# A graph network's node stage: the fourth normalisation's scale and offset taken from the third one's statistics

### What does this kernel compute?

```python
h  = layernorm(x + out + x @ Wskip.T + bskip, ln1_g, ln1_b)      # first
f  = leaky_relu(h @ W1.T + b1, 0.01) @ W2.T + b2
y  = layernorm(h + f, ln2_g, ln2_b)                              # second
x1 = layernorm(x + y)                                            # third, eps 1e-5
h1 = relu(layernorm(x1) * gamma + beta)                          # fourth, eps 1e-5
xl, xr = h1 @ W_l + b_l, h1 @ W_r + b_r                          # h1's norm is kept too
```

### What does the change do?

The fourth normalisation no longer takes its own statistics. Its input x1 has the mean 0 and the variance v / (v + eps), with v the third's variance, so that both normalisations together are (y3 - mean) / sqrt(v (1 + eps) + eps^2). ScalarE takes that root from the third's variance, right behind the third's own root; VectorE makes the scale `rstd4` and the offset `nbias4` for block s-5, in two tiles each, and ScalarE applies them in step s+1 to y3 instead of x1. VectorE's `bn_stats` and `bn_aggr` for the fourth go. GpSimd, before it writes y3, waits for the fourth normalisation of two blocks ago, and ScalarE's third normalisation loses that wait.

```diff
+        epssq = sb("epssq", [P, 1])
...
+        b.rstd4 = [sb(f"b_rstd4_{k}", [P, LANES]) for k in range(2)]
+        b.nbias4 = [sb(f"b_nbias4_{k}", [P, LANES]) for k in range(2)]
...
                     if since(g, 2):
                         eng.wait_ge(b.ln[2].applied, total(back(g, 2), LANES))
+                        eng.wait_ge(b.ln[3].applied, total(back(g, 2), LANES))
...
-                g = back(s, 6)
-                if active(g):
-                    eng.wait_ge(b.ln[2].applied, total(g, LANES))
-                    statistics(eng, b.ln[3], b.x1[parity(g)], g)
...
-                    aggregate(eng, b.ln[3], g)
...
                 g = back(s, 5)
                 if active(g):
+                    if since(g, 1):
+                        eng.wait_ge(b.ln[3].root, total(back(g, 1), 1))
+                        eng.wait_ge(b.ln[3].ready, total(back(g, 1), 2))
                     aggregate(eng, b.ln[2], g)
...
-                    reciprocals(eng, b.ln[3], g)
...
                     reciprocals(eng, b.ln[2], g)
+                    if since(g, 2):
+                        eng.wait_ge(b.ln[3].applied, total(back(g, 2), LANES))
+                    eng.wait_ge(b.ln[3].root, total(g, 1))
+                    eng.reciprocal(b.rstd4[parity(g)][:, :], b.ln[3].sd[:, :]).then_inc(b.ln[3].ready, 1)
...
-                    offsets(eng, b.ln[3], g)
...
                     offsets(eng, b.ln[2], g)
+                    eng.wait_ge(b.ln[3].ready, part(g, 2, 1))
+                    eng.scalar_tensor_tensor(out=b.nbias4[parity(g)][:, :], in0=b.ln[2].mv[:, :, 0], scalar=-1.0, in1=b.rstd4[parity(g)][:, :],
+                                             op0=ALU.mult, op1=ALU.mult).then_inc(b.ln[3].ready, 1)
...
                     root(eng, b.ln[2], g)
-                g = back(s, 6)
-                if active(g):
-                    root(eng, b.ln[3], g)
+                    if since(g, 1):
+                        eng.wait_ge(b.ln[3].ready, total(back(g, 1), 2))
+                    eng.activation(b.ln[3].sd[:, :], b.ln[2].mv[:, :, 1], ACT.Sqrt, bias=epssq[:, 0:1], scale=1.0 + EPS).then_inc(b.ln[3].root, 1)
...
-                    normalise(eng, b.ln[3], b.x1[parity(g)], b.z4, g)
+                    eng.wait_ge(b.ln[3].ready, total(g, 2))
+                    for j in range(LANES):
+                        q = slice(j * P, (j + 1) * P)
+                        eng.activation(b.z4[:, q], b.y3[parity(g)][:, q], ACT.Identity,
+                                       bias=b.nbias4[parity(g)][:, j:j + 1], scale=b.rstd4[parity(g)][:, j:j + 1]).then_inc(b.ln[3].applied, 1)
...
                         eng.wait_ge(b.x1_out[k], slot(back(g, 2), 16))
-                        eng.wait_ge(b.ln[3].applied, total(back(g, 2), LANES))
```

More of the change, by code:

```diff
@@ L30 @@
 EA0, ONE = 32, 64
-N_MEMSETS, N_PREP, SOFT, N_FIX = 20, 23, 10, 27
+N_MEMSETS, N_PREP, SOFT, N_FIX = 21, 23, 10, 27
 MC, EC, DC = 20, 21, 42
@@ L710, in _ @@
             eng.memset(epsc[:, :], EPS).then_inc(memset_done, 1)
+            eng.memset(epssq[:, :], EPS * EPS).then_inc(memset_done, 1)
             for k in range(2):
```

### What does the profiler show before the change?

How to read it: one execution, slowest core, us unless ns; L and a number is a source line. 1 busy time by engine, 2 the same in 40 slices (tenths; PEclk the granted TensorE clock), 3 DMA queues, 4 the chain that set the end, 5 groups by cost and what they waited for, 6 DMA issues and landing times. The chain is left out here.

```text
span 4038.8 us, 64773 instructions
## 1 busy us (share of the span) xinstructions
PE 1809.0 (45%) x9058; PEld 1362.1 (34%) x9058; DVE 3209.9 (79%) x13546; ACT 2272.3 (56%) x6967; POOL 2915.6 (72%) x2850
## 2 busy tenths in 40 slices
PE   5888888888698999989970000000000000000000
PEld 4766777777466666666650000000000000000000
DVE  5777777777698999989967888888888677777777
ACT  1333322333399999999963333333333476666676
POOL 5777777777477777777737777777777577777775
PEclk9999999999799999999975555555555555555555
DMA  3444444444344444444433444444444344444443
GB/s 93 135 137 137 137 137 136 136 134 135 109 150 157 149 157 157 157 152 154 155 114 112 129 127 126 130 131 122 130 131 126 96 127 118 123 120 125 119 121 109
DMA packets 267310, 530.44 MB, mean 131 GB/s; under 512 B 60381, under 2 KB 62881, under 8 KB 266929
## 3 DMA queue, kind: packets, MB, share of 16 engines
q1 hardware_dynamic: 191521, 370.97, 26.7%
q0 software_dynamic: 75408, 156.24, 15.4%
HBM read 318.76 MB, written 208.20 MB: 130 GB/s over the span
## 5 line engine op out<-in xcount | busy, mean ns | idle before, releaser
L611 POOL DMA_INDIRECT arena<-xl_d,srcs x392 | 390.8, 997 | 147.2 <-issue 119.3
L699 ACT ACTIVATE arena<-arena,b_ln_nbias,b_ln_rstd 128x128 f32<-128x128 f32 x1176 | 473.1, 492 | 18.0 <-DVE b_ln_nbias L687 18.0
L611 POOL DMA_INDIRECT arena<-xr_d,dsts x392 | 392.6, 1002 | 119.4 <-issue 79.5
L547 POOL DMA_INDIRECT arena<-in_x,srcs x392 | 375.5, 958 | 142.5 <-issue 141.9
L641 POOL DMA_INDIRECT arena<-gat_d,a_lasti x392 | 397.2, 1013 | 110.2 <-issue 94.1
L552 POOL DMA_INDIRECT arena<-in_x,dsts x392 | 384.6, 981 | 119.5 <-issue 97.2
L1565 PE MATMUL bank<-c_fixm,onesq 128*128 128x128 f32 x8 | 2.0, 438 | 1040.0 <-DVE c_fixt L1121 1040.0
L580 POOL DMA_INDIRECT arena<-agg_d,a_lasti x392 | 373.9, 954 | 118.6 <-issue 101.6
L1447 PE MATMUL bank<-ident,arena 128*128 128x128 f32 x1568 | 266.2, 296 | 208.6 <-DMA arena<-in_x,srcs 143.2
L1565 PEld LDWEIGHTS bank<-c_fixm,onesq 128*128 128x128 f32 x8 | 1.8, 327 | 1040.1 <-issue 1040.1
L760 DVE CUSTOM_DVE_ANT_0 arena<-bank,arena 128x129 f32<-128x129 f32 x784 | 196.8, 288 | 192.9 <-PE bank L1467 165.0
(11 more groups left out here) (204 smaller groups left out, 6841.3 us busy)
## 6 DMA issues: line engine op xcount, KB each, us to landing
state_d<-arena SPq DMA_DIRECT2D x98, 520.0 KB
arena<-xl_d SPq DMA_DIRECT2D x196, 256.0 KB, 2.8
gat_d<-arena SPq DMA_DIRECT2D x98, 272.0 KB, 2.6
agg_d<-arena SPq DMA_DIRECT2D x98, 256.0 KB
arena<-in_xT SPq DMA_DIRECT2D x98, 256.0 KB
arena<-in_x SPq DMA_DIRECT2D x98, 256.0 KB
x_d<-arena SPq DMA_DIRECT2D x98, 256.0 KB
xl_d<-arena SPq DMA_DIRECT2D x98, 256.0 KB
```

Source lines behind the costliest of these rows:

```text
L547: eng.indirect_dma_start(a.xs[ring(s, GATHERED)][:, j * P:(j + 1) * P], None, t["x"][:, :], bass.IndirectOffsetOnAxis(ap=srcs[:, at_col + ...
L611: eng.indirect_dma_start(buf[ring(s, GATHERED)][:, j * P:(j + 1) * P], None, tab[:, :], bass.IndirectOffsetOnAxis(ap=col[:, at_col + j:at_ ...
L699: eng.activation(dst[:, j * P:(j + 1) * P], src[:, j * P:(j + 1) * P], ACT.Identity, bias=ln.nbias[:, j:j + 1], scale=ln.rstd[:, j:j + 1]) ...
```

### What were the times without the change?

| | |
|---|---|
| time, median of 3 runs | 4041.8 us (4038.01 to 4044.09) |
| profiled execution, its own time | 4040.63 us |
| its span | 4038.8 us |
| mean granted TensorE clock | 0.734 |

### What did the forecast say?

ScalarE bounds the first node stage at 9.89 us a step; only the loop's return gains, eleven passes, 20 to 32 us, lower end taken: 4041.8 - 20 = 4022 us, range 4011 to 4036.

### Faster or slower?

New time over old: 1.0036, so close to no change.

| | before | after |
|---|---|---|
| time, median (lowest to highest) | 4042.21 us (4037.36 to 4044.09, 6 runs) | 4054.99 us (4053.36 to 4059.19, 6 runs) |
| ratio after / before | | 1.0036, 95% interval 1.0023 to 1.0049 |
| profiled execution / its span | 4040.63 / 4038.8 us | 4053.36 / 4051.6 us |
| stage B, first to last hT activation on ScalarE (before L1313, after L1315) | 979.85 us | 991.95 us |

The account below looks back on a forecast made before the run.

Parts of the forecast that it names:

- in the plain steps this buys nothing: Plain steps of the first node stage: less VectorE work gains nothing, as ScalarE has no gap in its 9.89 us.
- The prediction's way to the slower side: First node stage: new waits between ScalarE and VectorE hold ScalarE 0.3 us in each of 98 steps, 4071 us; slower 0.06.
- The gain at the loop's return: Return of the rolled loop: eleven passes gain 1.8 to 2.87 us each, 20 to 32 us; 20 us taken.
- The freed microsecond: At the loop's return VectorE arrives about a microsecond earlier, so most of its 1.62 us lateness hides behind ScalarE's normalisations.
- products of ScalarE's mid-step: At the loop's return VectorE's last work waits only for these, so VectorE arrives about a microsecond earlier.
- the last of the three waits: Around the loop's return ScalarE waits 1.07, 0.44 and 0.36 us for VectorE's means and variances; all should shrink or go.

### Why was the prediction wrong?

**What happened.** The change made the stage slower because its new wait on GpSimd, for the fourth normalisation of two blocks ago before y3 is overwritten (y3 is the input of the third normalisation, and the fourth now reads it too), closed a ring of dependencies, from ScalarE to GpSimd, on to VectorE and back, that is longer than ScalarE's own step. A plain step, one away from the return of the loop, grew from 9.89 to 10.17 us. Going round the ring in the kernel after: from the root of the third (1834.76 us) to the end of the fourth's normalisation 4.53 us, 0.18 until GpSimd starts y3, 3.85 for its three operations, and 1.61 until the next root of the third (1844.93): 10.17 us. ScalarE's own work fills 9.89 us. Without the wait GpSimd starts behind the second normalisation, one normalisation of about 1.5 us earlier, and the ring is about 8.6 us by this sum (an estimate), with room to spare. Shown by runs: the wait alone, added to the kernel before, took the plain step from 9.89 to 10.29 us and the time to 4059.57 us against 4035.8 beside it; four buffers of y3, which loosen it and leave all else of the change, took the step back to 9.89 us and the time to 4029.95 us, a ratio of 0.9985 (0.9975 to 0.9994).

**The step that failed: "in the plain steps this buys nothing", the change leaving ScalarE's work as it is.** That it buys nothing was right, that it costs nothing was taken for granted; it cost 0.28 us a step. The prediction counted ScalarE's and VectorE's work and never looked at the wait that moved to GpSimd, an engine off the path. A wait for "two blocks ago" sounds like slack of two steps, and the prediction gave it no term. In ScalarE's order the fourth's normalisation of that block stands directly behind the second's normalisation that GpSimd waits for anyway, so the wait was sure to bind, 1.5 us late in each step. The prediction's way to the slower side named 0.3 us a step and 4071 us. That the size came near (0.28 us) was luck: it looked for it in the root and scale made a step earlier, which with four buffers of y3 cost nothing. And 4071 us was too much: two of the steps behind the loop's return got shorter (about 10.77 to 10.51 us and 10.37 to 10.17 from one hT activation to the next), so that a whole pass of eight steps grew by 0.84 us and not by eight times 0.28.

**Two ways ended the ring, and only one showed.** In the kernel after, ScalarE's visible wait in a plain step is 0.17 us for the offset that VectorE makes for the first normalisation. That operation has two tensor inputs in SBUF and was held until GpSimd's last operation ended: 1.14 us instead of 0.16. In 100 us of the kernel after, all 8 such offsets that began inside a GpSimd operation took 1.00 to 1.14 us, the 20 others 0.14 to 0.16, while batch statistics with one tensor input took 0.84 to 0.89 us inside and 0.87 to 0.88 outside. The Trainium skill, "SBUF — State Buffer", section "Who interferes with whom", says that a VectorE instruction with two SBUF inputs contends with a GpSimd instruction that reads SBUF, and that one with at most one does not, outside its two-port modes; this trace agrees. But this stall did not set the step: made lane by lane with one tensor input each, the offset took 0.58 us and held nobody, and the plain step was still 10.14 us. Behind it stood the other end of the ring, y3's own readers: the third's statistics and their aggregation, in that kernel 1.56 us from GpSimd's end to the root, against 1.61 by way of the offset in the kernel after. The wait that a profile names is the one that came last; the next one was 0.05 us behind.

**The gain at the loop's return was mis-sized too.** The prediction had eleven passes of the loop gain at least 1.8 us each, since VectorE would come to the loop's return about a microsecond earlier. With the new wait loosened a pass took 81.11 us (1793.28 to 1874.39) against 81.99 before: 0.9 us, and 0.7 on the average of nine passes (81.17 against 81.89). The wait at the return is nearly as long as it was, in the kernel with four buffers of y3 (the first line is the root of the third normalisation, L1023 VectorE's last work before the return, L705 ScalarE's):

```profile
1786.15 0.28 ACT L700 ACTIVATE b_ln_sd<-b_ln_mv,epsc 128x4 f32<-128x4 f32 x1
...
1788.24 1.40 DVE L1023 SCALAR_TENSOR_TENSOR arena<-bank,cols,arena 128x512 f32<-128x512 f32 x2
...
1790.57 1.66 ACT L705 ACTIVATE arena<-arena,b_ln_nbias,b_ln_rstd 128x128 f32<-128x128 f32 x4
1791.39 0.89 DVE L673 BATCH_NORM_STATS2 b_ln_stats<-bank 128x6 f32<-128x128 f32 x4 [1.75 <-issue]
...
1793.28 0.30 ACT L700 ACTIVATE b_ln_sd<-b_ln_mv,epsc 128x4 f32<-128x4 f32 x1 [1.05 <-DVE b_ln_mv L682]
```

and in the kernel before (L694 the root, L1019 and L699 the last work):

```profile
1794.55 0.47 ACT L694 ACTIVATE b_ln_sd<-b_ln_mv,epsc 128x4 f32<-128x4 f32 x2
...
1796.80 1.40 DVE L1019 SCALAR_TENSOR_TENSOR arena<-bank,cols,arena 128x512 f32<-128x512 f32 x2
...
1797.44 3.20 ACT L699 ACTIVATE arena<-arena,b_ln_nbias,b_ln_rstd 128x128 f32<-128x128 f32 x8
```

VectorE's last work before the return ends at 1789.64, 2.59 us before ScalarE's (1792.23). Before the change it was 2.44 us (1798.20 and 1800.64). The freed microsecond became 0.15 us, and the return took even that: VectorE stood idle there 1.83 us on the average of ten returns, against 1.59 before. Where the rest went is in the groups of lines from 1700 to 2000 us, VectorE's reciprocals (busy us, mean ns | idle before, and for what), before and with four buffers of y3:

```profile
L683 DVE RECIPROCAL b_ln_rstd<-b_ln_sd 128x4 f32<-128x4 f32 x118 | 19.1, 174 | 4.7 <-ACT b_ln_sd L694 2.9
```

```profile
L689 DVE RECIPROCAL b_ln_rstd<-b_ln_sd 128x4 f32<-128x4 f32 x89 | 15.8, 178 | 31.9 <-ACT b_ln_sd L700 31.2
```

VectorE waits 31.2 us in some 29 steps, 1.1 us a step, for ScalarE's roots, where it waited 2.9. The prediction had VectorE's last work of a step wait only for products of ScalarE's mid-step; that work also stands in order behind the reciprocals, and these behind a root that ScalarE gives at its own time. The statistics that went stood ahead of the third's root; from that root to the end of VectorE's last work there are still 3.49 us (1786.15 to 1789.64) where there were 3.65 (1794.55 to 1798.20). This is read from the traces; no run takes the order away. What of the gain is real is the last of the three waits (0.36 us), gone, and the step behind the one with the return, 10.51 us instead of 10.77 from one hT activation to the next.

**What was right.** ScalarE bounds the stage, its plain step without the new wait is 9.89 us before and after, and dropping the statistics does gain when the wait is taken off: 4029.95 us against 4035.8, though 5.85 us and not 20.

### What carries over to other kernels?

When a change makes a buffer live longer, find the engine that has to wait for it now, and walk the new wait once round: through the operations behind it, back to the engine that ends it. If the way round is longer than the step of the bounding engine, the wait sets the pace, however idle the waiting engine is; "two blocks ago" is worth as much slack as the order of the releasing engine leaves, and more buffers are the remedy that worked here. And when work is taken from an engine that is paced by another, ask which wait in its order will absorb the time.

### What did the runs show of the hardware?

- In 100 us of the kernel after, a VectorE operation on 128x4 elements with two tensor inputs in SBUF took 1.00 to 1.14 us instead of 0.15 when it began inside a GpSimd operation on 128x512, and ended within 0.02 us of it; in the kernel with the offset made by lane, four with one tensor input and a scalar operand from SBUF took 0.58 us together in the same place.
- At each of ten returns of the loop of 8 steps VectorE stood idle with nothing that the profile shows to wait for: 1.55 to 1.67 us in the kernel before, 1.52 to 1.87 after, 1.69 to 2.01 with four buffers of y3, 1.18 to 1.50 with the wait alone and 2.39 to 2.77 with the offset by lane. The Trainium skill, "Runtime: NRT & Kernel Launch", section "Instruction fetch mechanics", says that a taken branch whose target is not in the window already fetched waits for a fetch. The gaps stand at the branch that closes the loop; that they are fetches no run here shows, nor why they differ.
